# A decoder layer on eight cores: each stack copied in three steps as its parts get ready, the copies of k issued from ScalarE's queue, the mask rows set in eight steps, and a new table of turns

## The chip, the cores and the metric

One Trainium2 chip, all 8 cores. Each core computes 16 of the 128 batch rows by itself, with no traffic between cores. The time is device microseconds of the slowest core, from one launch. A core has five instruction queues: TensorE (PE), VectorE (DVE), ScalarE (ACT), GpSimd (POOL) and SyncE (SP), and each of them runs its instructions strictly in the order in which they were written. Transfers are issued by an instruction on one of these queues (SP in the kernel before) and are then carried by the core's 16 DMA engines.

## The reference, cut to what matters

```python
# x, ctx: (128, 128, 256) float32; 16 heads of 16; 8 experts of width 64
x = layernorm(x + attn(x))            # q, k, v = x @ w_qkv + b_qkv; mask j >= i; softmax(q k^T / 4) v @ w_out + b_out
x = layernorm(x + xattn(x, ctx))      # q = x; k = v = ctx (no projection); mask |i - j| <= 64; @ w_proj^T + b_proj
x = layernorm(x + ffn(x))             # top-2 of 8 experts: softmax gate, silu(x Wu) * (x Wv), times Wo
```

## The kernel before, in words

A core's 16 batches k = 0 to 15 pass through three layers: first attention (i = 0), second attention (i = 1) and the experts. Projections and stacks of the first attention are made for two batches at once (a pair p = k // 2).

**Stacks.** The scores need more precision than one bf16 product gives, so q, k, ctx and x1 (the output of the first layer norm) are each split in three bf16 parts: part 0 is the rounded value, part 1 the rounded rest, part 2 the rest of the rest. Six products of parts are then computed by one matmul whose contraction runs over 6 x 16 rows: `stack_q` holds for each head the parts (0, 0, 0, 1, 1, 2) of q in rows 0 to 95, and `stack_k` and `stack_ctx` the parts (0, 1, 2, 0, 1, 0). So a stack takes six transfers from SBUF to SBUF: three of part 0, two of part 1 and one of part 2. Rows 96 and up hold mask rows, the same for all batches (`set_marks` on VectorE writes them once for each stack, for both ring halves at a time), and two rows for the negated maxima.

**One head of the chain, for q of a pair.** TensorE `project_qk` into `bank_l`; ScalarE `qk_head` writes part 0; VectorE `qk_rest` writes the rest; ScalarE `qk_middle` writes part 1; GpSimd `split_qk` writes part 2; then SyncE issues the six transfers (L461). x1 goes the same way (`transpose_x1`, `x1_head`, `x1_rest`, `x1_middle`, `split_x1`, and six transfers at L469), ctx too.

**Then, per batch and attention:** `scores` (TensorE, from the two stacks, L578) and `fine_mask` (L589) into `bank_s`; `maximum` (VectorE); `split_maxima` (GpSimd); `max_transpose` (TensorE, L597); `max_out` (ScalarE); one transfer `stack_max` (SyncE, L475) that puts the maxima into the stack; `scores_T` (TensorE, L610) into `bank_t`; `exponential` (ScalarE); `mask` (GpSimd); `weigh` (TensorE, L624); then the division, the output projection, the residual and the layer norm. The experts follow.

**What sets the order.** For each engine a table (`SYNC_PLAN`, `TENSOR_PLAN`, `SCALAR_PLAN`, `VECTOR_PLAN`, `GPSIMD_PLAN`) gives each step a turn for each batch or pair; `timetable` sorts by turn, and the engine's queue is written in that order. The turns are fixed numbers. In the kernel before SyncE issues every transfer; its step for q or k waits for part 2 and then issues six in a row:

```python
wait(sp, scoresT[i], UNITS * (2 * p - 2))
sp.wait_ge(part3[name], p + 1)
for c in range(TERMS):
    sp.dma_start(dst, part[name][:, parts[c]]).then_inc(stacked[name][ring], 16)
```

Of the kernel before, what the change touches and what calls it, by code (L numbers as in the profile page):

```python
# [50 lines left out]
    ("load_xT",): (0, 7, 37, 105, 276, 434, 658, 952),  # L51
    ("load_qkv_weights",): (1,),
    ("load_ctxT",): (2, 54, 122, 430, 785, 918, 1242, 1521),
    ("load_constants", 0): (4,),
    ("load_constants", 3): (8,),
    ("stack_qk",): (26, 39, 70, 83, 187, 215, 287, 350, 497, 560, 726, 789, 1014, 1097, 1375, 1406),
    ("load_x",): (43, 181, 270, 394, 663, 1119, 1163, 1492),
    ("load_constants", 1): (45,),
    ("stack_ctx",): (57, 127, 533, 824, 1069, 1301, 1545, 1788),
    ("stack_max1",): (104, 120, 178, 244, 345, 426, 590, 656, 822, 965, 1093, 1247, 1330, 1502, 1647, 1757),  # L60
    ("load_ctx",): (108, 341, 436, 450, 718, 968, 1244, 1496),
    ("load_constants", 2): (157,),
# [1163 lines left out]
```

## Time and profile before

| | |
|---|---|
| time, median of 3 runs | 357.36 us (356.73 to 357.82) |
| time of the profiled execution | 357.07 us |
| its span on the slowest core (core 1) | 355.3 us |
| spans of the 8 cores | 350.8 to 355.3 us |
| mean granted TensorE clock of the cores | 0.955 to 0.972 of full speed |
| TensorE busy on core 1 | 324.3 us, 91% |
| ScalarE busy on core 1 | 191.5 us, 54% |

The span runs from the first to the last instruction of a core; 357.07 less 355.3 is 1.8 us outside it. The busy time of TensorE is modelled from pipelined matmuls. "SPq" in a row is the time in which SyncE's queue issues a transfer; such issuing isn't counted as busy. L numbers are lines of the kernel before.

### The profile page before, as it was taken

The page shows a single profiled execution, that of the slowest core. Times are in us where ns is not written, and L with a number is a line of the kernel's source. Part 1 is how long each engine was busy: PE and PEld are TensorE (multiplying, and loading weights), DVE is VectorE, ACT ScalarE, POOL GpSimd, SP SyncE. Part 2 cuts the span into 40 slices and gives each one's busy share as a digit, 9 for nine tenths or more (in the row PEclk, how much of TensorE's full clock was granted, in tenths as well). Part 3 has the DMA queues.
Part 4 walks back from the last instruction along what each step waited for, and adds up shares of the span by engine and source line. Part 5 has one row for each costly group of instructions (what it writes and reads, how often), then busy time and mean ns, then how long its engine had stood idle before and what let it go on. Part 6 is the DMA issues. An engine that isn't in the chain of part 4 may idle for free.

```text
span 355.3 us, 10461 instructions; the slowest of 8 cores (350.8 to 355.3 us)
## 1 busy us (share of the span) xinstructions
PE 324.3 (91%) x3716; PEld 261.9 (74%) x3716; DVE 270.7 (76%) x617; ACT 191.5 (54%) x457; POOL 240.1 (68%) x455
## 2 busy tenths in 40 slices
PE   1578699689999999999999999999999999999893
PEld 1566488468788888788887778888887877778672
DVE  5899546648866888799688889868797978876674
ACT  2522367716774865475747655745657555455330
POOL 3584458838885877787757777868867856756321
PEclk9965869969999999999999999999999999999999
DMA  6689865563556325615445133635201422200000
GB/s 169 222 213 208 192 152 155 144 179 111 155 158 167 81 82 145 184 29 134 137 126 161 48 108 106 166 100 152 68 17 49 112 54 62 60 17 3 18 16 30
DMA packets 48541, 39.89 MB, mean 112 GB/s; under 512 B 6889, under 2 KB 45929, under 8 KB 48489
## 3 DMA queue, kind: packets, MB, share of 16 engines
q1 hardware_dynamic: 48489, 39.21, 41.1%
q8 instruction: 30, 0.49, 0.6%
q14 instruction: 22, 0.18, 0.2%
HBM read 11.67 MB, written 2.10 MB: 39 GB/s over the span
## 4 chain that ended last, share of the span: by engine, by line
PE 70%; SPq 12%; issue 6%; DMA 5%; DVE 3%; POOL 2%; ACT 2%; POOLq 0%; ACTq 0%; DVEq 0%
PE bank_l L689 11%; SPq L461 8%; PE bank_t L610 8%; PE bank_s L578 8%; PE bank_o L624 7%; PE bank_l L708 6%; PE bank_o L633 4%; PE bank_l L544 4%; PE bank_s L652 4%; PE bank_s L589 4%; PE bank_l L652 3%; PE bank_l L557 3%; PE bank_x L640 2%; SPq L469 2%; DMA stack_k<-part_k 2%
## 5 line engine op out<-in xcount | busy, mean ns | idle before, releaser
L903 DVE TENSOR_REDUCE negmax<-bank_s 128x4 f32<-128x512 f32 x128 | 86.0, 684 | 28.1 <-PE bank_s L589 27.3
L822 ACT ACTIVATE probs<-bank_t 128x512 f32<-128x512 f32 x128 | 75.0, 597 | 30.4 <-PE bank_t L610 17.5
L1088 POOL TENSOR_SCALAR_AFFINE_SELECT probs<-probs 128x512 f32<-128x512 f32 x64 | 41.8, 662 | 8.5 <-ACT probs L822 8.2
L624 PE MATMUL bank_o<-probs,val 128*32 128x128 f32 x1024 | 41.6, 279 | 0.1
L544 PE MATMUL bank_l<-xT_hl,wqkv_hl 128*128 128x256 f32 x192 | 32.9, 321 | 9.1 <-DVE wqkv_hl L882 7.3
L1093 POOL TENSOR_SCALAR_AFFINE_SELECT probs<-probs 128x256 f32<-128x256 f32 x64 | 28.7, 449 | 11.8 <-ACT probs L822 11.2
L544 PEld LDWEIGHTS bank_l<-xT_hl,wqkv_hl 128*128 128x128 f32 x192 | 28.3, 219 | 10.5 <-issue 10.1
L708 PE MATMUL bank_l<-wo_sb,hid 128*128 128x256 f32 x128 | 31.4, 388 | 0.7 <-ACT hid L870 0.7
L1112 POOL TENSOR_TENSOR rstd<-vareps,mhalf 128x1 f32<-128x1 f32 x48 | 28.1, 585 | 4.0
L624 PEld LDWEIGHTS bank_o<-probs,val 128*32 128x32 f32 x1024 | 24.8, 110 | 4.2 <-issue 2.0
L578 PE MATMUL bank_s<-stack_ctx,stack_x 99*128 99x128 bf16 x256 | 24.9, 222 | 3.3 <-issue 2.8
L1095 POOL TENSOR_SCALAR_AFFINE_SELECT probs<-probs 128x256 f32<-128x256 f32 x64 | 27.7, 433 | 0.0
L578 PE MATMUL bank_s<-stack_k,stack_q 99*128 99x128 bf16 x256 | 26.4, 235 | 1.3 <-DVE negmax L903 0.9
L589 PE MATMUL bank_s<-mask_sb,ident_b 128*32 128x128 bf16 x512 | 27.5, 232 | 0.0
L1164 POOL TENSOR_TENSOR x2T_hl<-x2T,x2T_hl 128x256 fp32r<-128x256 f32 x16 | 12.1, 754 | 21.9 <-ACT x2T_hl L853 21.9
L708 PEld LDWEIGHTS bank_l<-wo_sb,hid 128*128 128x128 f32 x128 | 23.1, 190 | 5.0 <-ACT hid L870 1.7
L610 PE MATMUL bank_t<-stack_q,stack_k 101*128 101x128 bf16 x256 | 24.2, 225 | 2.7 <-DMA stack_q<-negmax_T 2.7
L689 PE MATMUL bank_l<-wu_hl,x2T_hl 128*128 128x512 f32 x96 | 26.2, 408 | 0.5 <-POOL x2T_hl L1164 0.5
L1109 POOL TENSOR_SCALAR vareps<-meanvar 128x1 f32<-128x1 f32 x48 | 10.8, 226 | 22.9 <-DVE meanvar L943 22.8
L689 PE MATMUL bank_l<-wv_hl,x2T_hl 128*128 128x512 f32 x96 | 26.1, 407 | 0.0
L958 DVE TENSOR_SCALAR x<-z,meanvar,rstd 128x256 f32<-128x256 f32 x32 | 20.2, 631 | 5.9 <-POOL rstd L1112 5.8
L610 PE MATMUL bank_t<-stack_x,stack_ctx 101*128 101x128 bf16 x256 | 24.2, 220 | 0.0
(99 smaller groups left out, 758.4 us busy)
## 6 DMA issues: line engine op xcount, KB each, us to landing
stack_q<-part_q SPq DMA_DIRECT2D x48, 128.0 KB, 2.5
stack_k<-part_k SPq DMA_DIRECT2D x48, 128.0 KB, 2.5
stack_ctx<-part_ctx SPq DMA_DIRECT2D x48, 128.0 KB, 2.4
stack_x<-part_x SPq DMA_DIRECT2D x96, 64.0 KB, 2.1
xT_sb<-in_xT SPq DMA_DIRECT2D x8, 256.0 KB, 3.0
ctxT_sb<-in_ctxT SPq DMA_DIRECT2D x8, 256.0 KB, 2.8
xtok_sb<-in_x SPq DMA_DIRECT2D x8, 256.0 KB, 3.1
ctxtok_sb<-in_ctx_tok SPq DMA_DIRECT2D x8, 256.0 KB, 3.3
```

Of the source, the lines that this page charges most:

```text
L461: sp.dma_start(dst, part[name][:, parts[c]]).then_inc(stacked[name][ring], 16)
L544: mm = pe.matmul(bank_l[b][:, t * 2 * P:(t + 1) * 2 * P], wqkv_hl[:, wp, c, (2 * b + t) * P:(2 * b + t + 1) * P], xT_hl[:, ring, xp, c, :] ...
L578: pe.matmul(bank[:, a * P:(a + 1) * P], stacked_rows(q, slice(0, KS), k, h), stacked_rows(kk, slice(0, KS), k, h), start=True, stop=False, ...
L589: mm = pe.matmul(bank[rows].rearrange("p (a n) -> p a n", a=HPU)[:, :, c:c + MB], ident_b[:, rows], mask_sb[:, i, None, :].broadcast_to([P ...
L610: mm = pe.matmul(bank_t[u % 2][:, a * P:(a + 1) * P], stacked_rows(kk, slice(0, KS + 2), k, h), stacked_rows(q, slice(0, KS + 2), k, h), s ...
L624: mm = pe.matmul(bank_o[VW * a:VW * a + VW, u * P:(u + 1) * P], val[:, k % 4, HPU * u + a, :], probs[:, u, a, :], start=True, stop=True, t ...
L689: mm = pe.matmul(bank_l[n][:], x2T_hl[:, k % 2, xp, c, :], (wu_hl, wv_hl)[n][:, wp, c, :], start=(m == 0), stop=(m == len(PRODUCTS) - 1))
L708: mm = pe.matmul(bank_l[0][:, 0:D], hid[:, k % 2, f, :], wo_sb[:, f, :], start=(f == 0), stop=(f == FT - 1))
L822: act.activation(probs[:, u].rearrange("p a n -> p (a n)"), bank_t[u % 2][:], ACT.Exp, scale=SCALE).then_inc(exped[i], 1)
L903: dve.tensor_reduce(negmax[i][:, HPU * u:HPU * (u + 1)], bank_s[u % 2][:].rearrange("p (a n) -> p a n", a=HPU), AX_X, ALU.max, negate=True ...
L1088: pool.affine_select(out=pr, in_=pr, compare_op=ALU.is_ge, fill=0.0, base=0, pattern=[[0, HPU], [-1, P]], channel_multiplier=1).then_inc(m ...
L1093: pool.affine_select(out=hi, in_=hi, compare_op=ALU.is_ge, fill=0.0, base=0, pattern=[[0, HPU], [-1, W]], channel_multiplier=1)
```

## The change

Four things are changed.

1. Each stack is copied in three steps instead of one: three transfers as soon as part 0 is written, two after part 1, one after part 2. Their sum is the same six.
2. The steps for k (`stack_k`) are issued from ScalarE's queue, those for q, ctx and x1 still from SyncE's. 48 transfers move so.
3. The mask rows of a stack are set in two halves (one ring half each), eight steps in all, and the marks come by a load and a semaphore of their own (`load_marks`, `marks_in`). The other constants of group 0 (identities and fine masks) are loaded later, behind the first stack of q.
4. All tables have new turns: 2293 instead of 2208. The loads at the very start stand in another order too: ctxT and the marks ahead of xT and the weights.

```diff
 SYNC_PLAN = {
-    ("stack_qk",): (26, 39, 70, 83, 187, 215, 287, 350, 497, 560, 726, 789, 1014, 1097, 1375, 1406),
+    ("stack_q", 0): (26, 96, 189, 301, 506, 865, 1110, 1400),
...
 SCALAR_PLAN = {
+    ("stack_k", 0): (30, 69, 204, 326, 517, 784, 1129, 1411),
...
-    CONSTANTS = (4, 3, 4, 3)
+    CONSTANTS = (3, 3, 4, 3)
...
+        def terms_of(parts, part_no):
+            return [c for c in range(TERMS) if parts[c] == part_no]
+
+        def stack_pair(engine, name, p, parts, part_no):
+
+            for c in terms_of(parts, part_no):
+                dst = stack[name][term_rows(c), p % 2].rearrange("p (a t) n -> p a t n", t=2)
+                engine.dma_start(dst, part[name][:, part_no]).then_inc(stacked[name][p % 2], 16)
+
+        def stack_q_or_k(engine, k, part_no):
+
+            name, p = "qk"[k % 2], k // 2
+            wait(engine, scoresT[0], UNITS * (2 * p - 2))
+            if part_no == 0:
+                engine.wait_ge(qk_head, k + 1)
+            else:
+                engine.wait_ge((part2, part3)[part_no - 1][name], p + 1)
+            stack_pair(engine, name, p, (Q_PARTS, K_PARTS)[k % 2], part_no)
+
...
-            def stack_x1(k):
+            def stack_ctx(p, part_no):
+
+                wait(sp, scoresT[1], UNITS * (2 * p - 2))
+                sp.wait_ge((part1, part2, part3)[part_no]["ctx"], p + 1)
+                stack_pair(sp, "ctx", p, K_PARTS, part_no)
+
+            def stack_x1(k, part_no):
 
                 wait(sp, scoresT[1], UNITS * (k - 3))
-                sp.wait_ge(part3["x1"], k + 1)
-                for c in range(TERMS):
+                sp.wait_ge((part1, part2, part3)[part_no]["x1"], k + 1)
+                for c in terms_of(Q_PARTS, part_no):
                     dst = stack["x1"][term_rows(c), k % 4].rearrange("p (a t) n -> p a t n", t=2)
-                    sp.dma_start(dst, part["x1"][:, Q_PARTS[c], k % 2]).then_inc(stacked["x1"][k % 2], 16)
+                    sp.dma_start(dst, part["x1"][:, part_no, k % 2]).then_inc(stacked["x1"][k % 2], 16)
...
-                    if k == 0:
-                        pe.wait_ge(marks_set, 2 * i + 2)
+                    if k in (0, 2):
+                        pe.wait_ge(marks_set, 4 * i + 2 + k)
...
+                elif step == "stack_k":
+                    stack_q_or_k(act, 2 * p + 1, which[0])
...
-            def set_marks(n):
+            def set_marks(n, half):
...
+                groups = slice(half, half + 1) if n != 2 else slice(2 * half, 2 * half + 2)
```

What this moves in the queues is shown at three places. In these rows a bracket names the semaphores that the instruction waits for: `part3_q` counts part 2 of q as written, `qk_head` part 0 of q or k, `part2_q` part 1.

First SyncE, where the first stacks of q and k are issued. Before:

```order
L461 DMA stack_q<-part_q 16x8x512 [waits part3_q]
L461 DMA stack_q<-part_q 16x8x512 x5
L482 DMA xT_sb<-in_xT 128x512 [waits xT_lower]
L461 DMA stack_k<-part_k 16x8x512 [waits part3_k]
L461 DMA stack_k<-part_k 16x8x512 x5
L489 DMA xtok_sb<-in_x 128x2x256
```

The same place after the change, from the first copy of q on:

```order
L446 DMA stack_q<-part_q 16x8x512 [waits qk_head]
L446 DMA stack_q<-part_q 16x8x512 x2
L446 DMA stack_q<-part_q 16x8x512 [waits part2_q]
L446 DMA stack_q<-part_q 16x8x512
L446 DMA stack_q<-part_q 16x8x512 [waits part3_q]
L489 DMA ident_b<-in_ident_bf 128x128
L489 DMA mask_sb<-in_masks 128x64
L489 DMA ident_f<-in_ident 128x128
L516 DMA xT_sb<-in_xT 128x512 [waits xT_lower]
L446 DMA stack_ctx<-part_ctx 16x8x512 [waits part1_ctx]
```

The six copies of k are gone from SyncE, one copy of q instead of six stands behind the wait for part 2, and three constants have come in behind q. Further on the second pair's q, which stood directly behind the first ctx stack, now stands behind the first `stack_max` and a load of x.

Second ScalarE, from the first part 1 of q (L793, now L831) to the first values of v (`val`). Before:

```order
L793 CAST part_q<-rest_q 128x512 [waits qk_rest]
L778 ACTIVATE part_k<-bank_l,bqk_sb 128x256 [waits qk_psum]
L778 ACTIVATE part_k<-bank_l,bqk_sb 128x256
L844 CAST part_ctx<-ctxT_sb 128x512 [waits ctxT_in]
L797 CAST part_ctx<-ctxT_sb 128x512 [waits rest1_ctx]
L793 CAST part_k<-rest_k 128x512 [waits qk_rest]
L786 COPY val<-bank_l 128x16x16 [waits v_psum,val1_set]
```

After, up to the second values of v:

```order
L814 ACTIVATE part_k<-bank_l,bqk_sb 128x256 [waits qk_psum]
L814 ACTIVATE part_k<-bank_l,bqk_sb 128x256
L831 CAST part_q<-rest_q 128x512 [waits qk_rest]
L446 DMA stack_k<-part_k 16x8x512 [waits qk_head]
L446 DMA stack_k<-part_k 16x8x512 x2
L831 CAST part_k<-rest_k 128x512 [waits qk_rest]
L824 COPY val<-bank_l 128x16x16 [waits v_psum,val1_set]
L446 DMA stack_k<-part_k 16x8x512 [waits part2_k]
L446 DMA stack_k<-part_k 16x8x512
L446 DMA stack_k<-part_k 16x8x512 [waits part3_k]
L824 COPY val<-bank_l 128x16x16 [waits v_psum]
```

Six issues now stand between ScalarE's own steps, the last of them behind a wait for GpSimd (`part3_k`), and the second `val` stands behind that.

Third TensorE, around the first scores of the second pair (batch 2), the row that waits for `stacked_k1`. Before:

```order
L597 MATMUL bank_s<-ident_b,negmax_hl 32x128 [waits maxT_out1,max_lo1]
L544 MATMUL bank_l<-xT_hl,wqkv_hl 128x256 x6
L610 MATMUL bank_t<-stack_q,stack_k 128x128 [waits max_rows10]
L610 MATMUL bank_t<-stack_q,stack_k 128x128 x3
L578 MATMUL bank_s<-stack_k,stack_q 128x128 [waits maxT_out1,stacked_k1,stacked_q1]
```

After:

```order
L593 MATMUL bank_l<-wqkv_hl,xT_hl 128x256 [waits v_out,xT_lower]
L593 MATMUL bank_l<-wqkv_hl,xT_hl 128x256 x5
L646 MATMUL bank_t<-stack_q,stack_k 128x128 [waits exped1]
L646 MATMUL bank_t<-stack_q,stack_k 128x128 x3
L633 MATMUL bank_s<-ident_b,negmax_hl 32x128 [waits maxed1,max_lo1]
L646 MATMUL bank_t<-stack_q,stack_k 128x128 [waits exped1]
L646 MATMUL bank_t<-stack_q,stack_k 128x128 x3
L580 MATMUL bank_l<-xT_hl,wqkv_hl 128x256 [waits v_out,xT_lower]
L580 MATMUL bank_l<-xT_hl,wqkv_hl 128x256 x11
L614 MATMUL bank_s<-stack_k,stack_q 128x128 [waits stacked_k1,maxT_out1,stacked_q1,marks_set]
```

All four units of `scores_T` of batch 0 now stand ahead of batch 2's scores, where one did; 180 matmuls precede that row instead of 162. The first scores of batch 0 have 60 matmuls ahead of them in both orders. The first scores of the second attention have 420 ahead of them before and 406 after. The transposition of batch 0's maxima stood behind all four units of batch 1's scores and now stands behind two.

## Rows read from the trace of the kernel before

**Rows 1.** The page: busy time, share of the span and instructions of each engine.

```profile
PE 324.3 (91%) x3716; PEld 261.9 (74%) x3716; DVE 270.7 (76%) x617; ACT 191.5 (54%) x457; POOL 240.1 (68%) x455
```

**Rows 2.** The page: the chain that ended last, by engine and by line.

```profile
PE 70%; SPq 12%; issue 6%; DMA 5%; DVE 3%; POOL 2%; ACT 2%; POOLq 0%; ACTq 0%; DVEq 0%
PE bank_l L689 11%; SPq L461 8%; PE bank_t L610 8%; PE bank_s L578 8%; PE bank_o L624 7%; PE bank_l L708 6%; PE bank_o L633 4%; PE bank_l L544 4%; PE bank_s L652 4%; PE bank_s L589 4%; PE bank_l L652 3%; PE bank_l L557 3%; PE bank_x L640 2%; SPq L469 2%; DMA stack_k<-part_k 2%
```

**Rows 3.** Windows: length, busy PE, PEld, DVE, ACT, POOL, then clock, DMA share, GB/s.

```profile
0.00:12.00 12.00, 4.67 (x22) 4.70 (x23) 5.94 (x10) 3.29 (x5) 3.49 (x8) 1.00 0.72 212
12.00:28.00 16.00, 9.48 (x53) 8.34 (x53) 15.84 (x12) 6.62 (x15) 13.03 (x6) 0.74 0.67 188
28.00:45.00 17.00, 13.11 (x101) 9.60 (x100) 11.56 (x17) 4.72 (x11) 7.83 (x10) 0.70 0.92 199
45.00:72.00 27.00, 22.73 (x307) 19.15 (x304) 15.38 (x33) 18.57 (x43) 20.89 (x33) 0.88 0.60 153
72.00:80.00 8.00, 8.00 (x89) 5.64 (x90) 4.20 (x8) 1.31 (x3) 2.23 (x5) 0.65 0.66 184
80.00:100.00 20.00, 19.82 (x284) 15.86 (x283) 15.84 (x30) 13.68 (x34) 17.40 (x34) 1.00 0.49 143
100.00:300.00 200.00, 199.26 (x2476) 162.48 (x2475) 164.31 (x402) 121.88 (x298) 149.66 (x304) 1.00 0.38 105
300.00:355.30 55.30, 47.23 (x400) 36.14 (x398) 37.59 (x108) 21.42 (x53) 25.52 (x58) 0.99 0.09 28
```

**Rows 4.** Timeline of SyncE's queue: start us, length us, line, transfer, count.

```profile
3.19 0.47 SPq L493 DMA_DIRECT2D ctxT_sb<-in_ctxT  x1
...
15.44 3.82 SPq L461 DMA_DIRECT2D stack_q<-part_q  x6
...
20.29 3.69 SPq L461 DMA_DIRECT2D stack_k<-part_k  x6
...
30.43 4.79 SPq L461 DMA_DIRECT2D stack_q<-part_q  x6
35.26 3.72 SPq L461 DMA_DIRECT2D stack_k<-part_k  x6
39.54 0.72 SPq L475 DMA_DIRECT2D stack_q<-negmax_T  x1
...
60.29 3.72 SPq L461 DMA_DIRECT2D stack_k<-part_k  x6
...
64.76 3.72 SPq L469 DMA_DIRECT2D stack_x<-part_x  x6
```

**Rows 5.** Timeline of TensorE, with the idle time before and what ended it.

```profile
26.59 0.65 PE L578 MATMUL bank_s<-stack_k,stack_q 99*128 99x128 bf16 x4
...
39.01 0.22 PE L597 MATMUL bank_s<-ident_b,negmax_hl 128*32 128x128 bf16 x1 [0.45 <-DVE negmax L903]
...
43.38 0.50 PE L610 MATMUL bank_t<-stack_q,stack_k 101*128 101x128 bf16 x4 [1.55 <-DMA stack_q<-negmax_T]
44.31 0.58 PE L578 MATMUL bank_s<-stack_k,stack_q 99*128 99x128 bf16 x4 [0.43 <-DMA stack_k<-part_k]
...
71.98 0.58 PE L578 MATMUL bank_s<-stack_ctx,stack_x 99*128 99x128 bf16 x4 [2.79 <-issue]
```

**Rows 6.** Timeline of GpSimd: part 2 of the first k, and of the first x1.

```profile
17.48 2.79 POOL L1119 TENSOR_TENSOR part_k<-rest_k,part_k 128x512 bf16<-128x512 f32 x1 [0.39 <-ACT part_k L793]
...
61.72 0.67 POOL L1126 TENSOR_TENSOR part_x<-rest_x,part_x 128x256 bf16<-128x256 f32 x1
```

**Rows 7.** Timeline of VectorE: mask rows, and the last maxima of batch 0.

```profile
12.11 2.29 DVE L896 COPY stack_q<-marks 3x8192 bf16<-3x8192 bf16 x1
...
31.40 1.46 DVE L903 TENSOR_REDUCE negmax<-bank_s 128x4 f32<-128x512 f32 x2
```

**Rows 8.** Line L461 over the span: issue in ns, min/median/max; then us to landing.

```profile
L461 SPq DMA_DIRECT2D stack_k<-part_k x48: 546/583/1599, 20.3 to 229.6; - x48
...
DMA to landing us min/median/max: 2.3/2.5/7.3
```

More of the change, by code:

```diff
@@ new lines @@
+    ("scores_T", 1, 3): (404, 579, 659, 755, 892, 1034, 1171, 1300, 1485, 1609, 1732, 1868, 1982, 2036, 2142, 2175),
+    ("weigh", 1, 0): (407, 628, 690, 765, 916, 1057, 1195, 1345, 1520, 1623, 1767, 1886, 1998, 2052, 2135, 2192),
+    ("weigh", 1, 1): (435, 641, 693, 766, 938, 1060, 1208, 1348, 1523, 1626, 1769, 1890, 2000, 2055, 2160, 2195),
+    ("weigh", 1, 2): (436, 645, 695, 792, 942, 1063, 1210, 1373, 1525, 1628, 1772, 1898, 2004, 2056, 2161, 2197),
+    ("weigh", 1, 3): (444, 647, 698, 795, 945, 1065, 1214, 1376, 1527, 1631, 1774, 1901, 2005, 2059, 2164, 2198),
@@ new lines @@
+    ("att_out", 0): (200, 255, 352, 405, 548, 646, 858, 952, 1117, 1236, 1370, 1533, 1640, 1766, 1897, 1999),
[3 rows of a table added]
+    ("max_out", 1): (350, 509, 546, 656, 805, 982, 1093, 1224, 1384, 1541, 1681, 1820, 1922, 1968, 2082, 2138),
+    ("exponential", 1, 0): (382, 553, 632, 733, 870, 1006, 1125, 1277, 1444, 1590, 1716, 1848, 1961, 2003, 2110,
+        2163),
+    ("exponential", 1, 1): (390, 567, 653, 737, 883, 1013, 1153, 1284, 1451, 1596, 1722, 1854, 1970, 2014, 2131,
+        2171),
+    ("exponential", 1, 2): (402, 586, 668, 750, 891, 1024, 1160, 1304, 1468, 1608, 1733, 1863, 1983, 2037, 2145,
+        2178),
@@ L201 @@
[L201 removed]
+    ("set_marks", 0, 0): (4,),
+    ("split_qkv_weights", 0): (8,),
+    ("split_qkv_weights", 1): (12,),
+    ("set_marks", 1, 0): (14,),
+    ("ctx_rest",): (17, 116, 253, 706, 879, 1100, 1366, 1757),
+    ("qk_rest", 0): (20, 29, 60, 83, 141, 163, 247, 277, 403, 450, 570, 650, 934, 962, 1314, 1387),
+    ("qk_rest", 1): (22, 32, 78, 91, 146, 166, 259, 281, 408, 458, 575, 654, 936, 967, 1319, 1396),
@@ L225 @@
+    ("mask", 1, 3): (415, 629, 682, 768, 931, 1052, 1183, 1359, 1498, 1618, 1745, 1881, 1994, 2050, 2153, 2188),
+    ("inverse_std", 1): (547, 729, 836, 944, 1041, 1252, 1321, 1507, 1644, 1756, 1887, 2011, 2076, 2147, 2215, 2234),
+    ("x2T_lower",): (593, 812, 951, 1058, 1200, 1330, 1399, 1550, 1672, 1792, 1939, 2061, 2105, 2193, 2226, 2253),
+    ("inverse_std", 2): (796, 903, 1085, 1281, 1410, 1467, 1522, 1668, 1786, 1907, 2101, 2173, 2218, 2261, 2284,
+        2290),
 }
@@ L484, in _ @@
                     load_qkv_weights()
+                elif step == "load_marks":
+                    load_marks()
                 elif step == "load_constants":
@@ L497, in _ @@
                         .then_inc(ctxtok_in[ring], 16)
-                elif step == "stack_qk":
-                    stack_pair(0, "qk"[k % 2], p, (Q_PARTS, K_PARTS)[k % 2])
+                elif step == "stack_q":
+                    stack_q_or_k(sp, 2 * p, which[0])
                 elif step == "stack_ctx":
-                    stack_pair(1, "ctx", p, K_PARTS)
+                    stack_ctx(p, which[0])
                 elif step == "stack_x1":
-                    stack_x1(k)
+                    stack_x1(k, which[0])
                 elif step == "stack_max1":
@@ L1045, in _ @@
                 elif step == "set_marks":
-                    set_marks(which[0])
+                    set_marks(*which)
                 elif step == "maximum":
```

329 lines of the change are left out of this document (155 added, 174 removed), and 10 rows, old and new, of tables (SCALAR_PLAN, SYNC_PLAN).

## The prediction

> **What bounds the kernel now.** I first read the busy times: TensorE is busy for 91% of the span, no other engine for more than 76% [rows 1]. The windows show where its missing 31 us lie [rows 3]. From 100 to 300 us it is busy for 199.26 us of 200 at full granted clock (2.4 GHz): there only less matmul work would help, and the change adds and removes none. The first 72 us are different. TensorE is idle there for 12.00 - 4.67 = 7.3, 16.00 - 9.48 = 6.5, 17.00 - 13.11 = 3.9 and 27.00 - 22.73 = 4.3 us, and the granted clock averages 0.74, 0.70 and 0.88 after the first window and 0.65 from 72 to 80 us, a mixture of the two levels 1.0 and 0.5. The chain of waits agrees: 12% of the span is SyncE's queue issuing transfers, 8% at L461 alone, and 5% waiting for transfers [rows 2]. So the start is limited by stacks that come late, the middle by TensorE, and what the start gains reaches the end of the kernel if the middle stays full.
>
> **How the start runs.** SyncE issues the twelve copies of the first q and k from 15.44 to 19.26 and from 20.29 to 23.98 us, each only after part 2 [rows 4]. The first scores run at 26.59; the maxima of batch 0 are complete at 32.86 (31.40 + 1.46) [rows 7] and transposed at 39.01, the first `scores_T` runs at 43.38, the second pair's first scores wait for their copies until 44.31, and the second attention begins at 71.98 behind an idle 2.79 us [rows 5]. I follow these marks through the new order.
>
> **Start of the work.** ctxT and the marks now stand ahead of the weights in SyncE's queue. Such an issue takes 0.47 us [rows 4], two are 0.9 us; ctxT's 256 KB move in about 1.2 us at 212 GB/s [rows 3], so the loss is 0.9 to 2.1 us. I take 1.2.
>
> **First scores.** Before, six issues (3.7 us) stood behind part 2 of k; now one does (0.58 [rows 8]). That is 3.1 us. The rest of k also loses 2.29 us of mask rows ahead of it on VectorE [rows 7] and gets a third pair of weight-splitting instructions instead, so 0 to 1.5 us more. Against it, TensorE's 60 matmuls stand ahead of the first scores in both orders, and two of its projections wait for `val` copies that ScalarE now makes between its issues. 26.59 + 1.2 - 3.1 gives 24.7, with the other two 23 to 26. I take 24.0.
>
> **Maxima of batch 0.** From first scores to transposition it took 39.01 - 26.59 = 12.4 us [rows 5]: VectorE was splitting expert weights, and batch 1's scores stood ahead. Now the first such splitting and three half mask steps come ahead of the scores and the second splitting far behind, and half of batch 1's scores are passed. Four maxima at 0.73 us (1.46 / 2 [rows 7]) are 2.9 us, GpSimd's two small steps 0.5 to 2, the matmuls between about 1.5: 5 to 7 us. I take 6.3, so 30.3 us. Issue, landing and first `scores_T` took 43.38 - 39.01 = 4.4 us; with SyncE already waiting at that step, 4.2: 34.5 us, 8.9 earlier than before.
>
> **Second pair.** SyncE can issue its q only behind that maxima copy (until 31.3) and a load of x (to 31.9), then six copies at about 0.62 us: 35.6. Landing takes 2.5 us in the middle case, but it took 44.31 - 38.98 = 5.3 after the last k copy, when the DMA engines were busy for 0.92 of the window [rows 3, 4]. So 38.1 to 40.9; TensorE reaches that row at about 39.5 to 40. I take 40.0 against 44.31. By then it has done 180 matmuls instead of 162.
>
> The Trainium skill's page "DMA: Bandwidth & Descriptors", section "Issuing engines are not separate DMA queues", says that DMAs started by different engines run on the same 16 DMA engines and interleave, so that a second issuing engine saves only the issuer's time. Here the issuer's time is not small (3.7 us for a stack that lands 2.5 us after its last issue), so by the rows step one pays; by the rule the second pair, at 0.92 busy, would not move at all.
>
> **Second attention.** Before, 44.31 to 71.98 is 27.7 us, of which 4.3 idle, for 420 - 162 = 258 matmuls. Now 406 - 180 = 226 remain: 23.4 x 226 / 258 = 20.5 us, and I leave 1.0 idle: 61.5 us. The other 3.3 us of idleness go because x1's first copies no longer wait for part 2. Part 2 of x1 was ready at 62.4 [rows 6], SyncE was still issuing k from 60.29 on, and the x1 copies ended at 68.5 [rows 4]; now k isn't in that queue and one copy follows part 2. The x1 chain itself, moved by the 8.9 us of batch 0's `scores_T`, has part 2 at 53.5 and its stack at 53.5 + 0.6 + 3.5 = 57.6, ahead of 61.5. So TensorE's order decides there, not SyncE.
> That is 71.98 - 61.5 = 10.5 us, less the 14 matmuls put off (23.4 / 258 x 14 = 1.3): 9.2 us.
>
> **Clock.** After the idle 2.79 us the granted clock is 0.65 for 8 us, 2.8 us of lost full-speed time [rows 3, 5]. Without the idleness some of it stays: 0 to 2.8, I take 1.4.
>
> **Issues on ScalarE.** No row shows an issue on ScalarE. The nearest are SyncE's, 0.546 to 1.599 us, in the middle 0.583 [rows 8]. 48 of them are 28 us on an engine busy for 191.5; about 36, 21 us, fall behind the start. From 100 to 300 us ScalarE is idle for 200 - 121.88 = 78 us [rows 3], which hides them in bulk; three in a row (1.75 us) in front of an `exponential` may still delay a `weigh`. Bounds: 0 (all under the idleness) and 21 us (none). The rows are nearer to 0; I take 1.5.
>
> **At nothing.** The mask steps write the same bytes in halves, and after the start no mask step remains; the new turns of the last 55 us keep the same last links (experts of batch 15), where now one batch's experts more stand behind the last `scores_T`. That is TensorE work that fills its idleness there (55.3 - 47.2 = 8.1 us, about 5 of it after the last matmul), so I count 0, between -1.5 and +2 us. SyncE's queue gets 48 issues fewer, 28 us of time that nobody waits for in the middle.
>
> **Sum.** Against the profiled execution's 357.07 us (span 355.3 and 1.8 around it): 357.07 - 9.2 - 1.4 + 1.5 = 348.0. The median of the runs is 0.3 above the profiled one, so 348.3 us.
>
> **Rivals.**
> *The DMA engines bound the start.* They were busy for 0.92 of 28 to 45 us [rows 3]; the second pair's stacks, and all behind them, then come no earlier than before, except by what the engines did not use from 12 to 28 us: 16 x (1 - 0.67) = 5.3 us, of which the moved loads take some. For it: the 5.3 us landing. Against it: the share falls to 0.60 right after. Gain about 4: 353.3 us. This is what the page's rule would make of it.
> *More is gained.* If all idleness between 12 and 72 us but 3 us goes, and the clock stays at its full level, it is 11.7 + 2.8 less the costs above: about 13.5, 343.5 us. Against it: the weights still come later, and waits for `val` are added.
> *ScalarE's issues hold up the exponentials.* In-order, a copy waiting for part 2 from GpSimd holds all exponentials behind it, then `mask`, then `weigh`. It needs 10.6 us to eat the gain: half of the 21 us uncovered, or 1.8 us at each of the six later pairs. At 0.6 uncovered it is 348.3 - 1.5 + 12.6 = 359.4 us. Against it: 78 us of idleness, and between 100 and 300 us TensorE almost never waits.
> *The early copies do nothing*, because what is next in each queue is late anyway (SyncE waits at the maxima copy, TensorE's order is fixed): gain under 1 us, 357 us. Against it: the idle time at 43.9 ended with the k copies.
>
> **How the numbers follow.** Chances: forecast (345.5 to 351) 0.60; DMA bound 0.17; more gained 0.09; no effect 0.04; ScalarE holds up 0.10. The predicted time is the forecast's, 348.3. A range from 343.0 to 355.5 leaves out the last two and little of the others. A difference under 0.3% (1.1 us) can't be told from none here. Faster by over 0.3%: 0.60 + 0.17 + 0.09 = 0.86; within: 0.04; slower: 0.10.
>
> **What would show it.** Right: first scores at 23 to 26 us, first `scores_T` at 33 to 37, second pair's at 38 to 42, second attention at 60 to 64; SPq well under 12% of the chain; TensorE still over 99% busy from 100 to 290 us. Wrong: the second pair still waiting at 44 (DMA engines), or idle time of TensorE before `weigh` and ACTq in the chain in the middle (ScalarE). The forecast fails most easily if the middle is no longer full, since each 1% of it is 2 us.

## The result, and the profile after

The changed kernel took **359.73 us** (median of 7 runs, 357.62 to 363.97) against 357.36 us (355.7 to 358.08) of the kernel before on the same chip. The ratio is 1.006, with a 95% interval of 1.0031 to 1.0088: it is slower, by 2 us, where 348.3 us were forecast.

The profiled execution of the changed kernel was the longest of its seven, 363.97 us, with core 7 at 362.2 us; its eight cores average 355.7 us where those of the other six executions average 352.5, so what is read from it may be somewhat too poor, and single stretches are read on cores 3 and 4 (353.1 and 352.2 us; before 351.7 and 355.3).

On the average core the changed kernel isn't slower at all: 352.5 us, against 353.2 us in the profiled execution of the kernel before. The time is that of the slowest core, and in those six executions the slowest ends on average 5.2 us behind the average core; in the profiled execution of the kernel before it is 2.1 us, and in its executions beside the experiments 2.8 to 3.3 us. Why the cores have drifted apart isn't shown.

The page, which is that of core 7 (before: core 1), has the busy times and the chain of waits, by engine and by line, which answer [rows 1, 2]:

```profile
PE 327.2 (90%) x3716; PEld 266.0 (73%) x3716; DVE 266.6 (74%) x621; ACT 191.1 (53%) x457; POOL 238.9 (66%) x455
...
PE 64%; DMA 9%; issue 7%; POOL 6%; DVE 5%; SPq 4%; ACT 3%; ACTq 1%; POOLq 0%; DVEq 0%
PE bank_l L725 10%; PE bank_s L614 7%; PE bank_t L646 7%; PE bank_o L660 6%; PE bank_l L744 5%; DMA stack_q<-part_q 5%; PE bank_s L688 4%; PE bank_l L580 4%; PE bank_o L669 3%; PE bank_l L688 3%; PE bank_s L625 3%; PE bank_x L676 2%; PE bank_l L593 2%; DMA stack_k<-part_k 2%; SPq L446 2%
```

SyncE's issuing fell from 12% to 4% of the chain, as the change intends. In its place stand waits for transfers, 9% instead of 5%, and of them 5% for the copies of q alone; GpSimd and VectorE have 11% instead of 5%.

TensorE on core 4, the marks that answer [rows 5], and the idle time ahead of them; the last line is the start of the second attention on the same core before:

```profile
22.45 0.38 PE L614 MATMUL bank_s<-stack_k,stack_q 99*128 99x128 bf16 x4 [1.18 <-DMA stack_k<-part_k]
28.86 0.31 PE L633 MATMUL bank_s<-ident_b,negmax_hl 128*32 128x128 bf16 x1
33.02 0.62 PE L646 MATMUL bank_t<-stack_q,stack_k 101*128 101x128 bf16 x8
39.27 0.61 PE L614 MATMUL bank_s<-stack_k,stack_q 99*128 99x128 bf16 x8 [1.15 <-DMA stack_k<-part_k]
...
56.87 0.66 PE L676 MATMUL bank_x<-ident_f,att 128*128 128x128 f32 x2 [2.55 <-DVE rest_x L1046]
...
63.49 0.61 PE L614 MATMUL bank_s<-stack_ctx,stack_x 99*128 99x128 bf16 x8
...
99.62 0.55 PE L614 MATMUL bank_s<-stack_k,stack_q 99*128 99x128 bf16 x7 [1.73 <-ACT negmax_T L853]
...
134.16 0.66 PE L669 MATMUL bank_o<-ident_f,o_sb 128*128 128x128 f32 x4 [1.31 <-ACT o_sb L867]
...
70.91 0.38 PE L578 MATMUL bank_s<-stack_ctx,stack_x 99*128 99x128 bf16 x4 [0.92 <-issue]
```

Up to the first `scores_T` the start did nearly what was forecast: over the eight cores it came at 33.0 to 38.3 us (before 41.4 to 43.4), on average 6.8 us earlier. The second attention came at 63.5 to 68.9 (before 66.1 to 72.0), on average only 2.6 us earlier. On core 4 that is a lead of 70.91 - 63.49 = 7.4 us, on core 3 5.4 us, on cores 0 to 5 0.9 to 7.4; cores 6 and 7 have no lead and come 2.5 and 0.4 us later than before. So most of that first lead is gone by the second attention. The rest goes behind it: core 4 ends only 355.3 - 352.2 = 3.1 us earlier than before and core 3 1.4 us later; each of cores 0 to 5 has returned 2.6 to 6.9 us by then. The windows of core 4 (columns as in [rows 3]) show where; the last line is the same core before:

```profile
80.00:100.00 20.00, 17.88 (x268) 14.05 (x266) 14.12 (x32) 13.12 (x33) 13.80 (x27) 1.00 0.59 141
...
99.50:105.00 5.50, 5.38 (x56) 4.59 (x57) 3.50 (x11) 2.71 (x6) 3.19 (x7) 0.62 0.33 84
105.00:110.00 5.00, 5.00 (x53) 3.74 (x52) 2.48 (x6) 1.48 (x5) 2.15 (x5) 0.74 0.65 188
134.00:140.00 6.00, 5.84 (x33) 4.85 (x34) 2.17 (x9) 3.40 (x11) 4.93 (x10) 0.72 0.58 160
100.00:300.00 200.00, 197.23 (x2399) 161.62 (x2396) 156.39 (x390) 118.27 (x287) 148.73 (x300) 0.97 0.38 99
...
100.00:300.00 200.00, 198.45 (x2450) 161.32 (x2446) 163.76 (x401) 121.07 (x298) 149.12 (x302) 1.00 0.39 105
```

From 80 to 100 us TensorE is idle for 2.1 us. From 100 to 300 it is idle for 2.8 us (before 1.6), and its mean granted clock is 0.97, not 1.00 as before: 0.03 x 200 = 6 us of full-speed time. The clock is at a mixture of 1.2 and 2.4 GHz after 99.6 and after 134 us, each time behind an idle time of 1.3 to 1.7 us. On core 4 most of the loss in the middle is this clock; over the eight cores idleness and clock share it about evenly (the second table of the next section). What did TensorE wait for? ScalarE on core 4, ahead of the first two stalls (56.87 and 99.62):

```profile
51.47 0.55 ACTq L446 DMA_DIRECT2D stack_k<-part_k  x1
55.16 0.84 ACT L814 ACTIVATE part_q<-bank_l,bqk_sb 128x256 bf16<-128x256 f32 x2 [3.16 <-DMA stack_q<-part_q]
55.89 0.37 ACT L877 CAST part_x<-bank_x 128x256 bf16<-128x256 f32 x1
56.14 0.25 ACT L853 COPY negmax_T<-bank_s 32x128 bf16<-32x128 bf16 x1
...
98.51 0.84 ACT L814 ACTIVATE part_q<-bank_l,bqk_sb 128x256 bf16<-128x256 f32 x2 [2.05 <-DMA stack_q<-part_q]
99.24 0.24 ACT L853 COPY negmax_T<-bank_s 32x128 bf16<-32x128 bf16 x1
```

ScalarE's step `qk_head` writes part 0 of the next pair's q into the only `part_q`, and so waits until the six copies of the previous pair's q have landed. Behind it in the queue stand the head of x1 and the maxima that TensorE needs next. SyncE's timeline on core 4 shows how late those copies are:

```profile
48.49 1.87 SPq L446 DMA_DIRECT2D stack_q<-part_q  x3
...
86.28 3.12 SPq L503 DMA_DIRECT2D stack_x<-part_x  x5
89.58 2.11 SPq L446 DMA_DIRECT2D stack_q<-part_q  x3
91.74 0.66 SPq L509 DMA_DIRECT2D stack_x<-negmax_T  x1
92.50 1.88 SPq L446 DMA_DIRECT2D stack_q<-part_q  x3
```

The last issue ends at 50.36 and the wait at 55.16, 4.8 us later. The same at 94.38 and 98.51: 4.1 us. The page's rows of transfers (us to landing) changed too, from 2.5 us for q and for k before to:

```profile
stack_q<-part_q SPq DMA_DIRECT2D x48, 128.0 KB, 3.6
stack_k<-part_k ACTq DMA_DIRECT2D x48, 128.0 KB, 3.9
```

By the list of waits, ScalarE waited for q's copies in all for 4.8 to 9.4 us on the eight cores, before 0.2 to 3.1. Core 4:

```profile
ACT part_q L814 <- DMA stack_q<-part_q: 8.3, 5, 3.2
```

The sum of such waits isn't what counts: for the copies of q, k and ctx together it was 4.6 to 9.4 us before and 6.5 to 12.2 us after. What counts is the place, and what stands behind it in the queue.

The third stall is another one. There ScalarE had three copies of k to issue, which took 3.33 us, and `o_sb` behind them:

```profile
130.08 3.33 ACTq L446 DMA_DIRECT2D stack_k<-part_k  x3
133.52 0.59 ACT L867 COPY o_sb<-bank_o 128x512 f32<-128x512 f32 x1 [3.40 <-issue]
```

### The profile page after: what moved, and what is told of

Its sections match the earlier page's. It is cut to its first block, busy times and chain, and to the rows that moved or that the text cites. A ratio compares the mean times of both kernels' runs of the same rounds, so it can differ in the third digit from the quotient of the medians.

```text
span 362.2 us, 10527 instructions; the slowest of 8 cores (352.2 to 362.2 us)
## 1 busy us (share of the span) xinstructions
PE 327.2 (90%) x3716; PEld 266.0 (73%) x3716; DVE 266.6 (74%) x621; ACT 191.1 (53%) x457; POOL 238.9 (66%) x455
## 4 chain that ended last, share of the span: by engine, by line
PE 64%; DMA 9%; issue 7%; POOL 6%; DVE 5%; SPq 4%; ACT 3%; ACTq 1%; POOLq 0%; DVEq 0%
PE bank_l L725 10%; PE bank_s L614 7%; PE bank_t L646 7%; PE bank_o L660 6%; PE bank_l L744 5%; DMA stack_q<-part_q 5%; PE bank_s L688 4%; PE bank_l L580 4%; PE bank_o L669 3%; PE bank_l L688 3%; PE bank_s L625 3%; PE bank_x L676 2%; PE bank_l L593 2%; DMA stack_k<-part_k 2%; SPq L446 2%
## 5 line engine op out<-in xcount | busy, mean ns | idle before, releaser
L580 PE MATMUL bank_l<-xT_hl,wqkv_hl 128*128 128x256 f32 x192 | 34.9, 332 | 10.5 <-DVE wqkv_hl L920 9.6
L580 PEld LDWEIGHTS bank_l<-xT_hl,wqkv_hl 128*128 128x128 f32 x192 | 30.0, 230 | 12.1 <-issue 10.8
L1148 POOL TENSOR_SCALAR vareps<-meanvar 128x1 f32<-128x1 f32 x48 | 12.1, 251 | 34.7 <-DVE meanvar L982 34.1
L614 PEld LDWEIGHTS bank_s<-stack_k,stack_q 99*128 99x128 bf16 x256 | 17.6, 105 | 14.0 <-issue 12.2
L725 PE MATMUL bank_l<-wu_hl,x2T_hl 128*128 128x512 f32 x96 | 27.1, 418 | 0.2 <-DVE z L974 0.2
L725 PE MATMUL bank_l<-wv_hl,x2T_hl 128*128 128x512 f32 x96 | 27.1, 418 | 0.0
L625 PE MATMUL bank_s<-mask_sb,ident_b 128*32 128x128 bf16 x512 | 26.4, 232 | 0.0
L614 PE MATMUL bank_s<-stack_ctx,stack_x 99*128 99x128 bf16 x256 | 24.0, 224 | 0.8 <-DMA stack_x<-part_x 0.8
L646 PE MATMUL bank_t<-stack_x,stack_ctx 101*128 101x128 bf16 x256 | 23.3, 221 | 0.1
L867 ACT COPY o_sb<-bank_o 128x512 f32<-128x512 f32 x32 | 18.8, 587 | 8.2 <-PE bank_o L660 4.5
```

What stands on the lines that cost most here:

```text
L580: mm = pe.matmul(bank_l[b][:, t * 2 * P:(t + 1) * 2 * P], wqkv_hl[:, wp, c, (2 * b + t) * P:(2 * b + t + 1) * P], xT_hl[:, ring, xp, c, :] ...
L614: pe.matmul(bank[:, a * P:(a + 1) * P], stacked_rows(q, slice(0, KS), k, h), stacked_rows(kk, slice(0, KS), k, h), start=True, stop=False, ...
L625: mm = pe.matmul(bank[rows].rearrange("p (a n) -> p a n", a=HPU)[:, :, c:c + MB], ident_b[:, rows], mask_sb[:, i, None, :].broadcast_to([P ...
L646: mm = pe.matmul(bank_t[u % 2][:, a * P:(a + 1) * P], stacked_rows(kk, slice(0, KS + 2), k, h), stacked_rows(q, slice(0, KS + 2), k, h), s ...
L725: mm = pe.matmul(bank_l[n][:], x2T_hl[:, k % 2, xp, c, :], (wu_hl, wv_hl)[n][:, wp, c, :], start=(m == 0), stop=(m == len(PRODUCTS) - 1))
```

## The experiments

Three theories at first: **A**, ScalarE's issues of k return the gain; **B**, the new turns are worse in the middle; **C**, three steps make stacks later. After the first four runs, **W** was added: ScalarE's wait for the part buffer. The experiments ran on four chips, and each ratio is to the kernel before on the same chip (median 357.86 to 359.62 us), so between groups of kernels the ratios are compared, not the times.

| kernel | median us | ratio to before, 95% interval |
|---|---|---|
| changed kernel | 359.73 | 1.006 (1.0031 to 1.0088) |
| k_on_sp | 361.02 | 1.0067 (1.0034 to 1.01) |
| k_act_first2 | 360.2 | 1.0037 (1.0008 to 1.0065) |
| whole_on_sp | 402.54 | 1.1203 (1.1158 to 1.1248) |
| before_k_act | 383.95 | 1.0724 (1.0676 to 1.0772) |
| after_parts2 | 351.92 | 0.9838 (0.9785 to 0.9892) |
| before_parts2 | 357.22 | 1.0001 (0.9966 to 1.0037) |
| before_split | 370.13 | 1.0341 (1.0287 to 1.0395) |
| before_split_k0act | 370.82 | 1.0374 (1.0319 to 1.043) |
| parts2_k_on_sp | 361.01 | 1.0066 (1.0033 to 1.0099) |
| parts2_k_act_first2 | 360.1 | 1.0042 (1.002 to 1.0064) |
| after_partsq2 | 352.67 | 0.9823 (0.979 to 0.9856) |
| before_split_parts2 | 369.44 | 1.0319 (1.0284 to 1.0354) |
| after_k5late | 356.28 | 0.995 (0.9925 to 0.9975) |
| partsq2_k5late | 349.99 | 0.9794 (0.9764 to 0.9824) |

The second table has means over the eight cores of one profiled execution each: when the first `scores_T` and the second attention begin, and TensorE's busy time and granted clock from 100 to 200 us.

| kernel | first `scores_T`, us | second attention, us | TensorE busy, of 100 us | clock |
|---|---|---|---|---|
| before | 42.1 | 69.5 | 99.1 | 1.00 |
| changed kernel | 35.3 | 67.0 | 95.8 | 0.96 |
| k_on_sp | 34.9 | 69.7 | 94.6 | 0.99 |
| after_parts2 | 34.7 | 64.0 | 97.4 | 0.99 |
| after_partsq2 | 37.0 | 65.9 | 97.9 | 0.99 |
| parts2_k_on_sp | 35.4 | 70.5 | 95.4 | 0.99 |
| after_k5late | 35.7 | 67.7 | 97.3 | 0.98 |
| partsq2_k5late | 34.5 | 63.4 | 99.2 | 1.00 |

### Who issues k

`k_on_sp` moves the three steps of k to SyncE's table at the same turns; `k_act_first2` does so for pairs 2 to 7.

```diff
 SYNC_PLAN = {
+    ("stack_k", 0): (30, 69, 204, 326, 517, 784, 1129, 1411),
...
 SCALAR_PLAN = {
-    ("stack_k", 0): (30, 69, 204, 326, 517, 784, 1129, 1411),
```

> The changed kernel with the copies of k issued from SyncE's queue again, at the same turns. Theory A (ScalarE's issues and waits in the middle return the gain): the start loses 2 to 4 us of its 8 us gain, because q and k share a queue again, but the middle from 80 to 200 us is full again (TensorE over 99 us busy from 100 to 200), so 352 to 355 us, faster than the changed kernel by 5 or more. Theory B (the new turns themselves are worse in the middle): the stalls at 97 to 100 and 130 to 134 us stay, and the time is 360 to 363 us, since the start is later. Theory C (three steps instead of one make stacks later in the middle): as B, 358 to 362 us.

> The changed kernel with the copies of k issued from ScalarE for the first two pairs only, from SyncE for the six later ones. Theory A: the whole gain of the start stays and the middle is full: 348 to 351 us, faster than both kernels. Theory B and C: the start keeps its gain and the middle gives it back as in the changed kernel: 357 to 361 us.

Neither was faster than the changed kernel, so theory A in this plain form fell: the issues as a whole are not what returned the gain. The middle stayed nearly as poor without them: less is lost to the clock, more to idleness, and the second attention has no lead left (69.7 us). Core 3 of `k_on_sp`, where TensorE is idle for 3.3 of 50 us:

```profile
100.00:150.00 50.00, 46.66 (x590) 37.16 (x583) 35.41 (x85) 29.48 (x72) 35.63 (x73) 0.97 0.46 125
```

ScalarE's waits for the part buffers were still there; on core 3 it waited for q's copies for 9.7 us in all and for k's, now in the same queue, for 3.7.

```profile
ACT part_q L816 <- DMA stack_q<-part_q: 9.7, 5, 2.6
...
ACT part_k L816 <- DMA stack_k<-part_k: 3.7, 3, 2.0
```

`before_k_act` is the opposite edit in the kernel before: all six copies of k in one step on ScalarE, at before's turns.

```diff
-    ("stack_qk",): (26, 39, 70, 83, 187, ...),
+    ("stack_q",): (26, 70, 187, 287, 497, 726, 1014, 1375),
...
 SCALAR_PLAN = {
+    ("stack_k",): (39, 83, 215, 350, 560, 789, 1097, 1406),
```

> The kernel before with one edit: the six copies of k issued from ScalarE at the turn at which SyncE issued them. Theory A: six issues in a row (3.5 us) stand before exponentials in the middle: the second pair's scores come 2 to 3 us earlier, but the middle loses 5 or more: 360 to 364 us. Theory B and C: the issues hide under ScalarE's idleness, the time is 355 to 358 us.

It lost 7.2%, far more than any theory said. Its ScalarE timeline on core 3 shows one block of six where other steps are due, and what it costs the head of x1 behind it:

```profile
81.84 4.02 ACTq L431 DMA_DIRECT2D stack_k<-part_k  x5
85.96 0.37 ACT L841 CAST part_x<-bank_x 128x256 bf16<-128x256 f32 x1 [4.33 <-issue]
```

So issues on ScalarE are hidden only where the table leaves room for them. That before's table has no such room is read from this wait and the time; it wasn't tried apart.

### Turns and steps

`whole_on_sp` is `k_on_sp` with every stack copied by six issues at the turn of its third step.

```diff
-            for c in terms_of(parts, part_no):
+            for c in range(TERMS):
...
+            if part_no < 2:
+                return
```

> The changed kernel's turns and mask steps alone: each stack is copied by six issues in one step at the turn of its last step, all from SyncE. Theory A: the start is as before or 2 us earlier and the middle full: 355 to 358 us. Theory B: the start is as before and the middle has the stalls: 362 to 367 us. Theory C: the middle is full, 354 to 358 us, and faster than the version with three steps on SyncE.

It lost 12%, where theory B allowed 2.7%, and theory C predicted the wrong sign: under the new turns the three steps are worth 402.54 - 361.02 = 41.5 us. The new turns can't be judged without them. No theory had that.

`before_split` gives before's table the three steps (each at the first turn at which its data and its ring allow it); `before_split_k0act` also issues the very first k from ScalarE.

```diff
-    ("stack_qk",): (26, 39, 70, 83, 187, 215, ...),
+    ("stack_qk", 0): (14.3, 21.3, 44.3, 59.3, 183.3, 183.3, ...),
+    ("stack_qk", 1): (20.4, 32.4, 52.4, 73.4, 183.4, 183.4, ...),
+    ("stack_qk", 2): (26.5, 39.5, 70.5, 83.5, 187.5, 215.5, ...),
```

> The kernel before, its table of turns unchanged, with the stacks of q, k and x1 copied in three steps as their parts get ready, all from SyncE (ctx and the mask rows as before). Theory B (the new turns lose the middle, splitting by itself is good): the start gains 2 to 4 us and the middle stays full, 353 to 356 us. Theory C (splitting makes the stacks later in the middle, since an early step holds SyncE's queue): 358 us or more, with stalls before scores and scores_T between 80 and 200 us.

> As the kernel with before's turns and three steps, but the copies of the very first k are issued from ScalarE; the later pairs' from SyncE. Theory B: 2 us more of the start than that kernel, 351 to 354 us, faster than both kernels of the case. Theory C: 357 us or more.

Both lost over 3%. Under the old turns theory C holds in the time: three steps, put in by this rule, make that kernel slower. The reason given for it, early copies in front of more urgent ones in SyncE's queue, is argued here (one such place is shown below). The worth of the steps depends on the turns, so neither alone is the cause of the 2 us.

### The part buffer

`after_parts2` gives q and k two part buffers in turn, so that `qk_head` waits for the stack two pairs back; `after_partsq2` does this for q alone; `before_parts2` is the control.

```diff
-        part = {n: sb(f"part_{n}", [P, 3, KT, 2 * P], BF16) for n in ("q", "k", "ctx")}
+        part_ring = {n: sb(f"part_{n}", [P, 2, 3, KT, 2 * P], BF16) for n in ("q", "k")}
...
-                if p >= 1:
-                    act.wait_ge(stacked[name][(p - 1) % 2], 16 * TERMS * ((p - 1) // 2 + 1))
+                back = 1 if name == "ctx" else 2
+                if p >= back:
+                    act.wait_ge(stacked[name][(p - back) % 2], 16 * TERMS * ((p - back) // 2 + 1))
```

> The changed kernel with two buffers in turn for the parts of q and of k, so that ScalarE's step for part 0 no longer waits until the previous pair's stack has landed. Theory W (ScalarE, held by late landings of q copies, holds the maxima and exponentials behind it: the stalls near 55 and 98 us and the half clock after them): both stalls go, 3 to 4 us of idleness and as much of clock, 351 to 355 us, faster than before. Theory B (the order of the new table doesn't fit the real durations in the middle, whichever wait ends last): the stalls come back under other names a few us later, 357 to 360 us.

> The kernel before with the same two buffers for the parts of q and k, as a control. Both theories: no stall of before rests on this wait, 355.5 to 358.5 us, within 0.5% of before.

> The changed kernel with two buffers for the parts of q only. In the trace of the changed kernel the long waits of ScalarE name the copies of q, issued by SyncE behind other steps, and not those of k. Theory W in this form: nearly the whole effect of the two-buffer version, 351 to 353 us. Rival (the waits for k's copies take their place once q's are gone): 355 to 359 us.

This settles the main cause. The same edit is worth nothing before (1.0001) and takes the changed kernel from 1.006 to 0.9838, about 8 us of time (about 6 us on the average core), and q's buffer alone gives all of it that can be told (0.9823; the intervals overlap). Instructions, turns, transfers and queues are those of the changed kernel; only the wait for the reuse of the buffer is relaxed, which `qk_head` meets first and `qk_middle` and GpSimd's `split_qk` repeat. The ScalarE timeline of `after_partsq2` on core 3 has `qk_head` without a wait at both places:

```profile
56.32 0.84 ACT L820 ACTIVATE part_q<-bank_l,bqk_sb 128x256 bf16<-128x256 f32 x2
...
100.19 0.84 ACT L820 ACTIVATE part_q<-bank_l,bqk_sb 128x256 bf16<-128x256 f32 x2
```

Core 3 from 100 to 200 us, first the changed kernel, then `after_partsq2` (one core alone says little: the same core of `after_parts2`, its slowest, is busy for 95.8 us; the means are in the table):

```profile
100.00:200.00 100.00, 95.04 (x1187) 77.83 (x1188) 76.31 (x185) 59.79 (x145) 72.82 (x144) 0.97 0.42 112
```

```profile
100.00:200.00 100.00, 97.67 (x1245) 79.65 (x1243) 78.53 (x190) 61.87 (x150) 76.87 (x151) 0.98 0.46 120
```

The landings are as slow as in the changed kernel (3.7 us for q and 3.8 for k in the median), so it is the wait and not the landing itself that cost the time. The rival came in part: in `after_partsq2` ScalarE waits for k's copies for 5.6 to 8.2 us on the eight cores, in the changed kernel for 1.3 to 2.9. The longest of these waits ends at 27.54 us on core 3 (6.04 us), and the kernel gains all the same. The place of a wait counts again, not its sum. About 1 to 3 us of the gain are there at the second attention (67.0, 65.9 and 64.0 us in the table), the rest comes behind it.

With the buffers in place the question who issues k was asked again:

> The changed kernel with two buffers for the parts of q and k, and with all copies of k issued from SyncE again. Theory W (the loss of the changed kernel is ScalarE's wait for the part buffer): this version loses its waits for stack_k too and comes out well under its one-buffer twin (361.0 us). What is left against the two-buffer version with k on ScalarE (351.9) is the price of SyncE's queue: first scores and second pair 2 to 4 us later, 353 to 356 us. Rival (with k on SyncE the queue itself is too slow, whatever the buffers): 359 us or more.

> The changed kernel with two buffers for the parts of q and k, the copies of k from ScalarE for the first two pairs and from SyncE for the six later ones. Theory W with ScalarE's issues hurting in the middle: the stall at 130 us before o_sb goes, 349 to 351.5 us, faster than the two-buffer version. Rival (ScalarE's issues in the middle cost nothing, SyncE's queue is the scarcer one): 352 to 356 us.

Theory W missed both, and for the second its rival did too: the time is that of the one-buffer twins, though ScalarE no longer waits for the copies of q or k. With k in SyncE's queue, TensorE waits for stacks that this queue issues late, whatever the buffers. SyncE's share of the chain is 12% in `parts2_k_on_sp` against 2% in `after_parts2`, the second attention begins at 70.5 us instead of 64.0, and on core 3 TensorE is idle before batch 4's scores. The first line is SyncE's, the last copy of that pair's k, issued straight behind four constants and a load of ctx:

```profile
60.84 0.56 SPq L452 DMA_DIRECT2D stack_k<-part_k  x1
...
65.16 0.58 PE L622 MATMUL bank_s<-stack_k,stack_q 99*128 99x128 bf16 x4 [3.06 <-issue]
```

So with two buffers issuing k from ScalarE is worth 2.3%, or 8 us, under the new turns (1.0066 against 0.9838), and six pairs of the eight make nearly all of that up (1.0042). This is the opposite of theory A. With one buffer it was worth nothing (1.0067 against 1.006), since ScalarE's wait for q's buffer costs as much there. Under before's turns with three steps from SyncE two buffers bring next to nothing either (1.0319 in `before_split_parts2` against 1.0341):

> The kernel with before's turns and three steps from SyncE (370.1 us with one buffer), now with two buffers for the parts of q and k. Theory W: its loss is the same wait, q's last copy standing behind k's early ones in SyncE's queue while ScalarE waits for it; so 356 to 361 us, 9 or more faster than its twin. Rival (early steps hold SyncE's queue, and the maxima and x1 behind it come late): 366 to 371 us.

Theory W missed, its rival was right in the time. ScalarE's wait is gone, but the maxima's copy, issued at 64.16 us behind early copies of q, k and x1 (core 3), holds TensorE for as long:

```profile
66.08 0.61 PE L634 MATMUL bank_t<-stack_q,stack_k 101*128 101x128 bf16 x4 [4.00 <-DMA stack_q<-negmax_T]
```

### Three issues in a bad place

The step with the first three copies of the sixth pair's k, the one that held `o_sb` up, is moved behind it, in the kernel with two buffers for q and in the changed kernel itself:

```diff
-    ("stack_k", 0): (30, 69, 204, 326, 517, 784, 1129, 1411),
+    ("stack_k", 0): (30, 69, 204, 326, 517, 812, 1129, 1411),
```

> The changed kernel with two buffers for the parts of q (352.7 us), and the first three copies of the sixth pair's k moved on ScalarE from turn 784 to 812, behind the copies of o_sb, of v and of the maxima. If the idle time of 1.5 us near 133 us and the half clock behind it are due to these issues: 349.5 to 351.5 us. If their place doesn't matter, or the stack of k then comes late for its scores: 352 to 355 us.

> The changed kernel itself (one buffer) with the same three copies moved to turn 812. If the issues cost what the trace shows at 134 us: 357 to 358.5 us, still not faster than before, since the wait for q's part buffer stays. If the two losses aren't additive: 359 to 361 us.

Moving one step with three issues took the changed kernel from 1.006 to 0.995, about 4 us: at 356.28 us it is under both expectations and faster than before, which I had expected only of the buffer. With the buffer too, the step can't be told from none (0.9823 to 0.9794, with intervals that overlap: 0.979 to 0.9856 and 0.9764 to 0.9824). So the two losses may not simply add. ScalarE and then the windows' row of core 3 of `partsq2_k5late`:

```profile
126.63 0.59 ACT L873 COPY o_sb<-bank_o 128x512 f32<-128x512 f32 x1 [1.60 <-PE bank_o L665]
127.11 0.38 ACT L830 COPY val<-bank_l 128x256 f32<-128x256 f32 x1
127.38 0.25 ACT L859 COPY negmax_T<-bank_s 32x128 bf16<-32x128 bf16 x1
127.42 0.57 ACTq L451 DMA_DIRECT2D stack_k<-part_k  x1
...
100.00:200.00 100.00, 99.26 (x1269) 81.54 (x1268) 81.71 (x199) 62.75 (x151) 78.06 (x154) 1.00 0.45 125
```

`o_sb` now waits only for TensorE, and on all eight cores the middle is full again (99.2 us on average) at a clock of 1.00. This kernel, 2.1% below before (349.99 us), beats both kernels of the case.

## Why the prediction was wrong

**Start of the work, first scores, maxima, second pair.** Right in kind, a little off in size. First scores came at 22.5 to 27.9 us over the cores, on average 25.5 (24.0 forecast), first `scores_T` at 33.0 to 38.3, on average 35.3 (34.5), on core 4 the transposition at 28.86 (30.3) and the second pair at 39.27 (40.0).

**Second attention.** Much too large. Forecast 61.5 us, a gain of 9.2; measured 63.5 to 68.9, a gain of 2.6 on average, 7.4 on core 4, and on core 1, on which the forecast was made, 71.98 - 68.83 = 3.2. I had left 1.0 us of idleness and had the first x1 stack ready at 57.6 us. On core 4 TensorE was idle for 2.55 us ahead of 56.87 alone, and the head of x1 ran only at 55.89 us, behind the `qk_head` that waited for q's copies. Core 1 was also a poor one to forecast from: its 71.98 us were the latest of the eight (on average 69.5).

**Clock.** I gave +1.4 us for the clock after 72 us, from core 1, where it was 0.65 from 72 to 80 us; on core 4 it was 1.00 there before as after. Over the eight cores the clock from 72 to 100 us went from 0.975 to 1.00 on average, worth 0.7 us. New idle times put much more on the other side, in a stretch that I had left at nothing: 0.04 x 100 = 4 us on average from 100 to 200 us.

**Issues on ScalarE, the step that failed, and with it the premise that the middle stays full.** I priced the issues themselves (1.5 us) and asked only whether 78 us of idleness hides them. I didn't ask what else ScalarE waits for once q's stack comes by another route: in the changed kernel's queue `qk_head` of the next pair needs q's copies landed; SyncE issues these in three steps between others (near 90 us behind five copies of x1), and they land in 3.6 instead of 2.5 us. The x1 chain of the second attention and the full middle both rest on that. The wait stood at 0 in the sum and was worth about 8 us in the runs: 0.9838 and 0.9823 without it against 1.006. With the three misplaced issues moved too, the kernel takes 349.99 us, 1.7 above the forecast, so most of the distance lies in these two. My 1.5 us for issues was low as well: three of them alone are worth 1.1% with one buffer (1.006 to 0.995), about 4 us.

"SyncE's queue gets 48 issues fewer, 28 us of time that nobody waits for in the middle" was a reading of the old turns. Under the new ones, where k went back to that queue and ScalarE waited for no buffer, the kernel lost about 8 us. And one sum of the rivals is slightly off: 11.7 + 2.8 less the 1.5 for the issues is 13.0, not 13.5.

**Rivals.** The slower one named ScalarE's queue, in order, as the place, and at 359.4 us its time happens to be the measured one. That is luck in the main: its mechanism was the sum of issues left uncovered, half of 21 us. Issues do cost where they stand badly (about 4 us for three of them), but taking all of them off ScalarE gains nothing with one buffer (1.0067 against 1.006) and loses 8 us with two. Its chance of 0.10 was too small for a queue in which a wait had been made longer and nothing behind it moved.
The rival of the DMA engines wasn't what decided: the second pair came at 39.27, not 44. Yet something of it may be in the cause. When k is issued by ScalarE beside q by SyncE, q lands in 3.6 us; with both in one queue (`k_on_sp`) in 2.6. The Trainium skill's page "DMA: Bandwidth & Descriptors", section "Issuing engines are not separate DMA queues", says that such transfers interleave on the same 16 DMA engines. About 1 us more for each landing fits that, and so does `before_k_act`, where the copies of q and of k stand at different turns and q lands in 2.4 us; no run shows that interleaving is the reason. The same section of the Trainium skill's page calls the issuing time saved usually small relative to the transfer itself. Here it wasn't small: with two buffers it was worth about 8 us.

**What stays open.** Why the slowest core of the changed kernel ends 5.2 us behind its average core. Why `before_split` and `before_k_act` lose as much as they do was read from single waits, not tried apart. Whether the stall near 55 us or the one near 98 us weighs more was not tried either.

## What to carry to other kernels

When a transfer is moved or split, list every wait for its completion: the readers, and also the step that reuses its source buffer, with all that is queued behind that step. A second source buffer, here 3 KB in each partition, can be what makes a faster issue order pay (0.982 instead of 1.006). When a time is that of the slowest of several cores, forecast from the average of them: one core's marks, here core 1's, can be the extreme. And busy share says little about in-order issues: what counts is which instruction stands directly behind each of them.

## What the runs showed of the hardware

On core 4 of the changed kernel, idle times of TensorE of 1.3 to 1.7 us in a full stretch were each followed by 5 us or more at a mean granted clock of 0.62 to 0.74. By the windows above that is 5.5 x 0.38 + 5.0 x 0.26 = 3.4 us of full-speed time behind the idle 1.73, and 6.0 x 0.28 = 1.7 behind 1.31. It isn't so each time: on core 3 the clock stayed at 1.00 behind 1.35 us of idleness at 101.25, and was 0.50 for 6 us behind 1.58 us at 133.14. On core 4 an issue on ScalarE took 553 to 2057 ns with a median of 621 (SyncE's in [rows 8]: 546, 583 and 1599), and the three at 130.08 us took 3.33 us together:

```profile
L446 ACTq DMA_DIRECT2D stack_k<-part_k x48: 553/621/2057, 14.1 to 229.6; - x48
```
